# A fused graph-attention stage: selectors and one-hots made in pairs on ScalarE, and the scatter matmul moved up behind the select on TensorE

## The chip, the core and the metric

One core of one Trainium2 chip. The metric is the device time of one execution in microseconds (us). TensorE (PE; its weight loads are shown apart as PEld), VectorE (DVE), ScalarE (ACT) and GpSimd (POOL) each run their own instructions in order and wait for one another on semaphores; SyncE (SP) issues transfers.

## What is computed

Two message-passing layers over a graph of 6250 nodes and 200000 edges, which are sorted by their destination. The change lies in the first, an attention layer with 8 heads of 32:

```python
score = jnp.einsum('ehd,ehd->eh', Q[dst], K[src]) / np.sqrt(HD)
score = score + jax.nn.relu(efeat @ W1 + b1) @ W2 + b2
m = jax.ops.segment_max(score, dst, num_segments=n)
ex = jnp.exp(score - m[dst])
alpha = ex / jax.ops.segment_sum(ex, dst, num_segments=n)[dst]
out = jax.ops.segment_sum(alpha[:, :, None] * V[src], dst, num_segments=n)
```

The second layer sends `h @ weight[rel]`, gated, along the edges and adds it up by destination. It is not touched.

## The kernel before

The kernel has phases one after another: edge tables, projections to Q, K and V, the fused attention stage (`attend`, some 2430 us), the messages of the second layer, and their sums. `attend` walks through 832 steps. A step takes 256 edges (two per partition) against one block of 128 nodes. Four steps are a quad, the unit of the edge network (784 steps have edges for it, so 196 quads); sixteen are a chunk, the unit of the softmax.

Every engine runs its own list of slots (`body`, one pass of 32 slots unrolled, `u` the slot in it and `s` the step). The order inside a slot is the order in which the engine issues, and nothing reorders it. Slot `s` holds work of several steps: the query part of step `s` or a few ahead, and the value part of a step 21 or 22 behind (`LATE = R + 5`), since the softmax of a whole chunk lies between.

ScalarE in a slot (L1118 on): `measure(s + 3)` and `pick(s + 3)` make a step's selector, a 0/1 matrix of node by edge, as Relu(1 - Abs(node - dst)), 256 columns in bf16. `measure_dst(s - LATE)` and `hot(s - LATE)` make the transposed one-hot of edge by node in two halves of 128 columns. Between them stand the takes out of PSUM for the edge network: `take_ef` and `take_mlp` in the first slot of a quad, `take_hidden` in its second and fourth. In the sixth slot of a chunk `weights` takes two exponentials.

TensorE in a slot (L1221 on): `select(s + 1)`, six matmuls of 256 columns in bf16 that fetch Q by the selector into `p_q`; in the first slots of a chunk one part of the softmax chain of the chunk before (`score`, `up`, `down`, `turn_drop`, in slots 0, 2, 4 and 5); a part of the edge network (`hidden` in the first and third slot of a quad, 64 rows of weights; `mlp_out` in the second and fourth, 32 columns of weights; `turn_ef` after it in the fourth); and last `add_up(s - LATE - 1)`, fp32 matmuls of 264 columns by the one-hot into `sums`.

VectorE in a slot: `dot(s)` (prod from `p_q` and the gathered keys, then a reduction), in slots 0 to 4 of a chunk the scans and joins of the softmax chain (`forward` needs score, `carry` needs up, `drop` needs down), `weigh(s - LATE)` (values times weights; for one step of each chunk on GpSimd), and `add(s - LATE - 1)`, which needs that step's add_up. GpSimd issues two gathers for a step, which wait for the prod of four steps before.

Three couplings tie the lists: `select` waits for the prod two steps back (`p_q` has two buffers), `add_up` for its step's weigh, its one-hot and the add two steps back (`sums` has two), and `pick` and `hot` for the buffers they write (`PICKS = 4`, `HOTS2 = 2`).

Of the kernel before, what the change touches and what calls it, by code (L numbers as in the profile page):

```python
# [14 lines left out]
BF16 = mybir.dt.bfloat16  # L15
I32 = mybir.dt.int32
ALU = mybir.AluOpType
ACT = mybir.ActivationFunctionType
# [776 lines left out]
PICKS = 4  # L795
POOLED = (R - 1,)
OWN = [r for r in range(R) if r not in POOLED]
HOTS2 = 2
PASSES = STEPS // SLOTS
QUADS = SLOTS // U  # L800
LANES = 4
# [8 lines left out]
def attend(nc, t, q, att, edge_attr, w1, b1, w2, b2, kv_d, mlp_d, dstrow_d, pens_d, line_d, src_d):  # L810
    ctx, sb, ps, sem = phase(nc)
    RH = R * H
    with ctx:
# [6 lines left out]
        hid = sb("hid", [P, 2, U, P])  # L820
        mlp = sb("mlp", [P, P, 2])
        dsts = sb("dsts", [P, 2, U, 2 * P], BF16)
        far_node = sb("far_node", [P, 2 * P], BF16)
        pickT = sb("pickT", [P, PICKS, 2 * P], BF16)
        far_dst = sb("far_dst", [P, 2, P])
        onehot = sb("onehot", [P, HOTS2, 2, P])
        idx = sb("idx", [P, 2, 2 * R], I32)
        rows = sb("kv_rows", [P, LANES, 2, LANE])
# [114 lines left out]
        def _(sp):  # L943
            def load_dsts(m, x):
                if not (isinstance(m, int) and m < 2):
                    sp.wait_ge(pick_ready, U * (m - 1))
                four = dstrow_d[bass.ds(U * m, U), :].rearrange("(a s) e -> a (s e)", a=1)
                sp.dma_start(dsts[:, x, :, :].rearrange("p s e -> p (s e)"), four.to_broadcast([P, 2 * P * U])).then_inc(dsts_in[x], 16)

# [108 lines left out]
        @block.scalar  # L1058
        def _(act):
            def take_ef(m):  # L1060
                act.wait_ge(ef_turned, m + 1)
                nc.scalar.activation(efT[:, :, :], p_hid[0][:, :].rearrange("p (g e) -> p g e", g=U), ACT.Copy).then_inc(efT_ready, 1)  # L1062

            def take_hidden(m, half):
                act.wait_ge(hid_done[half], m + 1)
                for k in range(2):
                    nc.scalar.activation(hid[:, k, :, :], p_hid[k][:, :].rearrange("p (g e) -> p g e", g=U), ACT.Relu,  # L1067
                                         bias=b1s[:, half:half + 1]).then_inc(hid_ready[half], 1)

            def take_mlp(m):  # L1070
                act.wait_ge(mlp_done, m + 1)
                if not first(m):
                    act.wait_ge(mlp_stored, 16 * m)
                nc.scalar.activation(mlp[:, :, :].rearrange("r p k -> r k p"),
                                     p_mlp[:, 0:2 * P].rearrange("r (k p) -> r k p", k=2),
                                     ACT.Identity, bias=b2s[:, :]).then_inc(mlp_taken, 1)

            def measure(s, x, u, n):

                if u == 0:  # L1080
                    act.wait_ge(dsts_in[x], 16 * (n + 1))
                if not first(s):
                    act.wait_ge(pick_ready, s)
                nc.scalar.activation(far_node[:, :], dsts[:, x, u, :], ACT.Abs, scale=-1.0, bias=t["node"][:, 0:1]).then_inc(far_ready, 1)

            def pick(s, u):
                act.wait_ge(far_ready, s + 1)
                if not (isinstance(s, int) and s < PICKS):
                    act.wait_ge(q_done, s + 1 - PICKS)
                nc.scalar.activation(pickT[:, u, :], far_node[:, :], ACT.Relu, scale=-1.0,  # L1090
                                     bias=t["one"][:, 0:1]).then_inc(pick_ready, 1)

            def measure_dst(s):
                if not first(s):
                    act.wait_ge(hot_ready, s)
                for k in range(2):
                    nc.scalar.activation(far_dst[:, k, :], t["iota"][:, :], ACT.Abs, scale=-1.0,  # L1097
                                         bias=t["dst"][:, bass.ds(2 * s + k, 1)]).then_inc(fard_ready, 1)

            def hot(s, x):  # L1100
                act.wait_ge(fard_ready, 2 * s + 2)
                if not (isinstance(s, int) and s < HOTS2):
                    act.wait_ge(summed, s + 1 - HOTS2)
                nc.scalar.activation(onehot[:, x, :, :], far_dst[:, :, :], ACT.Relu, scale=-1.0,  # L1104
                                     bias=t["one"][:, 0:1]).then_inc(hot_ready, 1)

            def weights(c, x):
                act.wait_ge(drop_turned, c + 1)
                if not first(c):
                    act.wait_ge(scaled, c)  # L1110
                nc.scalar.activation(scale[:, :], p_scale, ACT.Exp).then_inc(scale_ready, 1)
                if not (isinstance(c, int) and c < 2):
                    act.wait_ge(weighed, len(OWN) * (c - 1))
                    act.wait_ge(pooled, len(POOLED) * (c - 1))
                nc.scalar.activation(wgt[:, x, :, :, :].rearrange("p k r h -> p k (r h)"),  # L1115
                                     p_back.rearrange("p (k e) -> p k e", k=2), ACT.Exp).then_inc(wgt_ready, 1)

            def body(i):  # L1118
                for u in range(SLOTS):
                    s = SLOTS * i + u  # L1120
                    m = QUADS * i + u // U
                    c = 2 * i + u // R - 1
                    if is_step(s + 3):
                        measure(s + 3, (u + 3) // U % 2, (u + 3) % U, QUADS // 2 * i + (u + 3) // (2 * U))
                    if is_step(s - LATE):
                        measure_dst(s - LATE)
                    if u % U == 0 and is_quad(m + 1):
                        take_ef(m + 1)
                    if u % U == 0 and is_quad(m):
                        take_mlp(m)  # L1130
                    if u % U == 1 and is_quad(m + 1):
                        take_hidden(m + 1, 0)
                    if u % U == 3 and is_quad(m + 1):
                        take_hidden(m + 1, 1)
                    if is_step(s + 3):
                        pick(s + 3, (u + 3) % PICKS)
                    if is_step(s - LATE):
                        hot(s - LATE, (u - LATE) % HOTS2)
                    if u % R == 5 and is_chunk(c):
                        weights(c, (u // R - 1) % 2)  # L1140

            for s in range(3):
                measure(s, 0, s, 0)
                pick(s, s)
            act.wait_ge(w_in, WIN)
            take_ef(0)
            take_hidden(0, 0)
            take_hidden(0, 1)
            passes(act, body)

        @block.tensor
        def _(pe):
# [22 lines left out]
                    last.then_inc(mlp_done, 1)  # L1175

            def select(s, u, b):
                pe.wait_ge(pick_ready, s + 1)
                if not (isinstance(s, int) and s < 2):
                    pe.wait_ge(prod_done, s - 1)  # L1180
                for k in range(2):
                    for part in range(3):
                        last = nc.tensor.matmul(p_q[u % 2][:, k * D:(k + 1) * D], pickT[:, u % PICKS, k * P:(k + 1) * P],  # L1183
                                                q[:, bass.ds(b, 1), part * D:(part + 1) * D].rearrange("p b d -> p (b d)"),
                                                start=(part == 0), stop=(part == 2))
                last.then_inc(q_done, 1)
# [28 lines left out]
                last.then_inc(drop_turned, 1)  # L1215

            def add_up(s, u, c):
                pe.wait_ge(hot_ready, s + 1)
                if u % R in POOLED:
                    pe.wait_ge(pooled, len(POOLED) * c + POOLED.index(u % R) + 1)  # L1220
                else:  # L1221
                    pe.wait_ge(weighed, len(OWN) * c + OWN.index(u % R) + 1)
                if not (isinstance(s, int) and s < 2):
                    pe.wait_ge(added, s - 1)
                for k in range(2):
                    last = nc.tensor.matmul(sums[u % 2][:, 0:KV - D], onehot[:, u % HOTS2, k, :], values(u % SLOTS)[:, k, :],  # L1226
                                            start=(k == 0), stop=(k == 1))
                last.then_inc(summed, 1)

            def body(i):  # L1230
                for u in range(SLOTS):
# [3 lines left out]
                    if is_step(s + 1):  # L1235
                        if u == 0 or (u + 1) % LOADS == 0:
                            ahead = load_four(nc, pe, t["block"], s if u == 0 else s + 1, 0, BLOCKS - 1)
                        select(s + 1, u + 1, ahead[(u + 1) % LOADS])
                    if is_chunk(c):
                        if u % R == 0:  # L1240
                            score(c, (u // R - 1) % 2)
# [14 lines left out]
                            mlp_out(m + 1, 1)  # L1256
                    if u % U == 3 and is_quad(m + 2):
                        turn_ef(m + 2)
                    if is_step(s - LATE - 1):
                        add_up(s - LATE - 1, u - LATE - 1, 2 * i + (u - LATE - 1) // R)  # L1260

            select(0, 0, block_of(nc, pe, t, 0))
            pe.wait_ge(w_in, WIN)
# [644 lines left out]
```

## Time and profile before

| | |
|---|---|
| median of 3 runs | 5421.86 us (5421.21 to 5422.06) |
| the profiled execution | 5423.78 us, of which the span (first to last instruction) is 5422.0 |
| busy, share of the span | PE 86%, DVE 61%, ACT 61%, POOL 62% |
| fused stage | from about 213 to 2647 us, granted clock 1.00 in nearly all of it |
| 500 to 1000 us (in the stage) | PE 486.0, DVE 466.9, ACT 460.2, POOL 387.9 busy of 500; DMA 0.84 |

A timeline row gives the start and the length of one instruction or of a run of equal ones, then engine, line, operation, output and inputs; in brackets, how long its engine stood idle before it and what ended that. A matmul's end is modelled and overlaps the next, so on PE the distance between two starts tells more than the lengths. A slot and a chunk are found by their first select (L1183); the chunk read below starts at 1515.08.

### The profile page before, as it was taken

To read this page: it belongs to the slowest core of one execution; us is meant where nothing else is said; L and a number is where in the kernel's file an instruction comes from. 1 tells how busy PE (TensorE), PEld (TensorE's weight loads), DVE (VectorE), ACT (ScalarE), POOL (GpSimd) and SP (SyncE) were. 2 spreads that over 40 slices of the span, in tenths; PEclk is the share of its full clock that TensorE was granted. 3 is DMA by queue.
4 is the path that set the end of the run, shared out by engine and by line. 5 is a ranking of instruction groups with operands and counts; after the bars stand their busy time and mean duration, and the time that the engine had idled before them with its cause. 6 is when DMAs were issued, how large, how long until landed. Compare 5 with 4: busy or idle time off the path is not lost. (4 is left out here: it accounts for less than half of the span.)

```text
span 5422.0 us, 89845 instructions
## 1 busy us (share of the span) xinstructions
PE 4659.5 (86%) x20748; PEld 2708.1 (50%) x20749; DVE 3311.3 (61%) x7106; ACT 3304.8 (61%) x7926; POOL 3379.6 (62%) x3364
## 2 busy tenths in 40 slices
PE   8899999999999999998899999777777777676766
PEld 5455555555555555554444444344444444444443
DVE  6489999999999999999633333333333333333334
ACT  3499999999999999997544444333333333333333
POOL 0277777777777777777200000477777777777776
PEclk9899999999999999999999999766666667777677
DMA  4588888888888888887444443333333333333334
GB/s 140 157 247 244 242 243 243 240 245 241 245 242 242 244 243 245 242 241 225 133 140 143 141 140 140 123 105 106 105 105 105 105 106 105 105 105 105 105 105 142
DMA packets 542017, 932.63 MB, mean 172 GB/s; under 512 B 102705, under 2 KB 351631, under 8 KB 541712
## 3 DMA queue, kind: packets, MB, share of 16 engines
q0 software_dynamic: 208384, 648.75, 40.9%
q1 hardware_dynamic: 333328, 280.23, 16.9%
q8 instruction: 141, 2.31, 0.2%
q14 instruction: 164, 1.34, 0.1%
HBM read 795.82 MB, written 132.87 MB: 171 GB/s over the span
## 5 line engine op out<-in xcount | busy, mean ns | idle before, releaser
L1033 POOL DMA_INDIRECT kv_rows<-kv_d,idx x1664 | 1790.3, 1076 | 550.0 <-issue 395.0
L1828 PE MATMUL m_sums<-m_rows,m_oh 128*128 x3328 | 1389.7, 566 | 589.6 <-ACT m_rows L1808 514.8
L1765 POOL DMA_INDIRECT m_rows<-msg_d,m_idx x1568 | 1486.5, 948 | 507.4 <-issue 472.8
L1808 ACT ACTIVATE m_rows<-m_rows,m_norm 128x256 f32<-128x256 f32 x1568 | 710.8, 500 | 1267.0 <-DMA m_rows<-msg_d,m_idx 1267.0
L1828 PEld LDWEIGHTS m_sums<-m_rows,m_oh 128*128 128x128 f32 x3328 | 836.6, 275 | 1142.9 <-issue 1019.9
L1850 DVE TENSOR_TENSOR agg<-agg,m_sums 128x256 f32 x832 | 350.3, 421 | 1296.1 <-PE m_sums L1828 1292.5
L1226 PE MATMUL sums<-kv_rows,onehot 128*128 128x264 f32 x3328 | 942.3, 406 | 29.1 <-issue 20.9
L1226 PEld LDWEIGHTS sums<-kv_rows,onehot 128*128 128x128 f32 x3328 | 565.9, 190 | 467.5 <-issue 260.3
L1698 PE MATMUL p_m<-wr,h1T 128*128 128x512 f32 x1568 | 710.8, 596 | 0.0
L1183 PE MATMUL p_q<-shelf,pickT 128*128 x4992 | 688.4, 274 | 21.3 <-ACT pickT L1090 10.1
L1279 DVE TENSOR_TENSOR prod<-p_q,kv_rows 128x512 f32<-128x512 f32 x832 | 566.8, 681 | 54.6 <-DMA kv_rows<-kv_d,idx 30.7
L1183 PEld LDWEIGHTS p_q<-shelf,pickT 128*128 128x128 bf16 x4992 | 479.1, 98 | 228.4 <-issue 74.3
L1284 DVE TENSOR_REDUCE dots<-prod 128x16 f32<-128x512 f32 x832 | 570.6, 686 | 28.8
L1067 ACT ACTIVATE hid<-p_hid,b1s 128x512 f32<-128x512 f32 x784 | 494.8, 682 | 144.4 <-PE p_hid L1163 144.3
L1365 DVE TENSOR_TENSOR kv_rows<-kv_rows,wgt 128x528 f32<-128x528 f32 x780 | 580.9, 745 | 2.6 <-ACT wgt L1115 2.6
L1097 ACT ACTIVATE far_dst<-t_iota,t_dst 128x128 f32<-128x128 f32 x1664 | 569.8, 393 | 0.8
L1539 POOL TENSOR_TENSOR x_res<-x_res,bos 128x256 f32<-128x256 f32 x49 | 35.6, 726 | 751.0 <-DMA x_res<-in_x_dram 723.7
L1381 DVE SCALAR_TENSOR_TENSOR shelf<-shelf,t_keep,sums 128x264 f32 x832 | 402.4, 484 | 102.3 <-PE sums L1226 91.3
L1586 DVE TENSOR_SCALAR msg<-p_m,gate 128x256 f32<-128x256 f32 x392 | 171.6, 479 | 460.2 <-PE p_m L1698 457.5
L1104 ACT ACTIVATE onehot<-far_dst,t_one 128x256 f32<-128x256 f32 x832 | 419.9, 505 | 47.8 <-PE sums L1226 46.5
L1163 PE MATMUL p_hid<-efT,w1s 64*128 64x512 f32 x1568 | 446.0, 646 | 0.8 <-ACT efT L1062 0.8
L1698 PEld LDWEIGHTS p_m<-wr,h1T 128*128 128x128 f32 x1568 | 287.5, 191 | 285.8 <-issue 283.4
(194 smaller groups left out, 4003.2 us busy)
## 6 DMA issues: line engine op xcount, KB each, us to landing
msg_d<-msg SPq DMA_DIRECT2D x196, 512.0 KB
dsts<-dstrow_d SPq DMA_DIRECT2D x208, 256.0 KB
ef_raw<-in_edge_attr_dram SPq DMA_DIRECT2D x195, 256.0 KB
kv_rows<-kv_d,idx POOLq DMA_INDIRECT x1664, 4.2
m_rows<-msg_d,m_idx POOLq DMA_INDIRECT x1568, 2.7
kv_d<-kvo SPq DMA_DIRECT2D x49, 260.0 KB, 2.1
pens<-pens_d SPq DMA_DIRECT2D x52, 192.5 KB
emlp<-mlp_d SPq DMA_DIRECT2D x52, 128.0 KB
```

What stands on the lines that cost most here:

```text
L1033: pool.indirect_dma_start(rows[:, lane, k, a:a + KV], None, kv_d[:, :], bass.IndirectOffsetOnAxis(idx[:, half, c:c + 1], 0)).then_inc(gath ...
L1067: nc.scalar.activation(hid[:, k, :, :], p_hid[k][:, :].rearrange("p (g e) -> p g e", g=U), ACT.Relu, bias=b1s[:, half:half + 1]).then_inc( ...
L1097: nc.scalar.activation(far_dst[:, k, :], t["iota"][:, :], ACT.Abs, scale=-1.0, bias=t["dst"][:, bass.ds(2 * s + k, 1)]).then_inc(fard_read ...
L1183: last = nc.tensor.matmul(p_q[u % 2][:, k * D:(k + 1) * D], pickT[:, u % PICKS, k * P:(k + 1) * P], q[:, bass.ds(b, 1), part * D:(part + 1 ...
L1226: last = nc.tensor.matmul(sums[u % 2][:, 0:KV - D], onehot[:, u % HOTS2, k, :], values(u % SLOTS)[:, k, :], start=(k == 0), stop=(k == 1))
L1279: nc.vector.tensor_tensor(prod[:, :, :], p_q[u % 2][:, :].rearrange("p (k d) -> p k d", k=2), keys(u), ALU.mult).then_inc(prod_done, 1)
L1284: nc.vector.tensor_reduce(dots[:, x, :, u % R, :], prod[:, :, :].rearrange("p k (h c) -> p k h c", h=H), AX.X, ALU.add).then_inc(dots_done, 1)
L1365: nc.vector.tensor_tensor(v, v, wgt[:, x, :, u % R, :].unsqueeze(3).to_broadcast([P, 2, H, HD1]), ALU.mult).then_inc(weighed, 1)
L1698: last = nc.tensor.matmul(p_m[c % 4][:, :], hT[:, s, half, :], wr[:, half, 2 * c:2 * c + 2, :], start=(half == 0), stop=(half == 1))
L1765: pool.indirect_dma_start(rows[:, u, k, :], None, msg_d[:, :], bass.IndirectOffsetOnAxis(idx[:, u // HALF, c:c + 1], 0)).then_inc(gathered ...
L1808: last = nc.scalar.activation(rows[:, u, k, :], rows[:, u, k, :], ACT.Copy, scale=norm[:, bass.ds(2 * g + k, 1)])
L1828: last = nc.tensor.matmul(sums[u % BANKS][:, 0:D], onehot[:, u % HOTS, k, :], rows[:, bass.ds(slot, 1), k, :].rearrange("p a d -> p (a d)" ...
```

## The change

ScalarE makes selectors and one-hots for two steps at a time. `select_pair(s + 2)` stands in even slots: one Abs of 512 columns and, right behind it, one Relu of 512. In odd slots four distance passes of 128 stand first and one Relu of 512 behind them (`hot`). The takes of the edge network and of the MLP come after these. `far_node`, `far_dst` and `onehot` hold twice as much (`HOTS2 = 4`). The semaphores `pick_ready` and `hot_ready` count pairs, and all that waits on them is adapted, the dsts load of SyncE among them. On TensorE `add_up` moves from the slot's end to right behind `select`, ahead of the softmax parts and of the edge network.

```diff
-HOTS2 = 2
+HOTS2 = 4
...
-                    sp.wait_ge(pick_ready, U * (m - 1))
+                    sp.wait_ge(pick_ready, U * (m - 1) // 2)
...
+            def select_pair(s):
+                m, u, n = s // U, s % U, s // 2
                 if u == 0:
+                    act.wait_ge(dsts_in[m % 2], 16 * (m // 2 + 1))
+                wait(act, pick_ready, n)
+                nc.scalar.activation(far_node[:, :, :], dsts[:, m % 2, u:u + 2, :], ACT.Abs, scale=-1.0,
+                                     bias=t["node"][:, 0:1]).then_inc(far_ready, 1)
+                act.wait_ge(far_ready, n + 1)
+                wait(act, q_done, s + 2 - PICKS)
+                nc.scalar.activation(pickT[:, s % PICKS:s % PICKS + 2, :], far_node[:, :, :], ACT.Relu, scale=-1.0,
                                      bias=t["one"][:, 0:1]).then_inc(pick_ready, 1)
...
             def measure_dst(s):
+                wait(act, hot_ready, s // 2)
+                for k in range(4):
...
+            def hot(s):
+                act.wait_ge(fard_ready, 2 * s + 4)
+                wait(act, summed, s + 2 - HOTS2)
+                nc.scalar.activation(onehot[:, s % HOTS2:s % HOTS2 + 2, :, :].rearrange("p s k n -> p (s k) n"), far_dst[:, :, :],
+                                     ACT.Relu, scale=-1.0, bias=t["one"][:, 0:1]).then_inc(hot_ready, 1)
...
-                    if is_step(s + 3):
-                        measure(s + 3, (u + 3) // U % 2, (u + 3) % U, QUADS // 2 * i + (u + 3) // (2 * U))
-                    if is_step(s - LATE):
+                    if u % 2 == 1 and is_step(s - LATE):
                         measure_dst(s - LATE)
+                    if u % 2 == 0 and is_step(s + 2):
+                        select_pair(s + 2)
+                    if u % 2 == 1 and is_step(s - LATE):
+                        hot(s - LATE)
                     if u % U == 0 and is_quad(m + 1):
                         take_ef(m + 1)
...
-                    if is_step(s + 3):
-                        pick(s + 3, (u + 3) % PICKS)
-                    if is_step(s - LATE):
-                        hot(s - LATE, (u - LATE) % HOTS2)
...
                         select(s + 1, u + 1, ahead[(u + 1) % LOADS])
+                    if is_step(s - LATE - 1):
+                        add_up(s - LATE - 1, u - LATE - 1, 2 * i + (u - LATE - 1) // R)
                     if is_chunk(c):
...
-                    if is_step(s - LATE - 1):
-                        add_up(s - LATE - 1, u - LATE - 1, 2 * i + (u - LATE - 1) // R)
```

## Rows read from the trace of the kernel before

**Rows 1.** Windows: one chunk. Stretch, length, then busy us of PE, PEld, DVE, ACT, POOL.

```profile
1515.08:1560.93 45.85, 44.86 (x287) 27.03 (x286) 42.98 (x82) 42.41 (x107) 35.99 (x34) 1.00 0.84 243
```

**Rows 2.** Timeline, PE, two quads. Columns: start us, length us, engine, line, operation.

```profile
1539.70 0.82 PE L1183 MATMUL p_q<-shelf,pickT 128*128 x6
...
1544.81 0.82 PE L1183 MATMUL p_q<-shelf,pickT 128*128 x6
1545.56 1.13 PE L1163 MATMUL p_hid<-efT,w1s 64*128 64x512 f32 x4
1546.62 1.16 PE L1226 MATMUL sums<-kv_rows,onehot 128*128 128x264 f32 x4
1547.61 0.82 PE L1183 MATMUL p_q<-shelf,pickT 128*128 x6
...
1548.93 0.66 PE L1156 MATMUL p_hid<-t_ident,ef_raw 128*128 128x128 f32 x4
1549.42 1.06 PE L1226 MATMUL sums<-kv_rows,onehot 128*128 128x264 f32 x4
1550.32 0.82 PE L1183 MATMUL p_q<-shelf,pickT 128*128 x6
```

**Rows 3.** Timeline, DVE: slot 0, the first newly weighted step, an ordinary slot.

```profile
1517.15 0.69 DVE L1292 TENSOR_TENSOR_SCAN fwd<-pens,p_soft 128x256 f32<-128x256 bf16 x1
1517.76 1.36 DVE L1365 TENSOR_TENSOR kv_rows<-kv_rows,wgt 128x528 f32<-128x528 f32 x1
...
1533.71 0.70 DVE L1365 TENSOR_TENSOR kv_rows<-kv_rows,wgt 128x528 f32<-128x528 f32 x1
...
1543.22 0.68 DVE L1279 TENSOR_TENSOR prod<-p_q,kv_rows 128x512 f32<-128x512 f32 x1
...
1545.55 0.68 DVE L1279 TENSOR_TENSOR prod<-p_q,kv_rows 128x512 f32<-128x512 f32 x1
```

**Rows 4.** Timeline, PE: slot 0 and the two waits of the chunk.

```profile
1515.08 0.82 PE L1183 MATMUL p_q<-shelf,pickT 128*128 x6
1515.74 0.61 PE L1195 MATMUL p_soft<-t_ident,dots 128*128 128x128 f32 x4
...
1516.71 1.13 PE L1163 MATMUL p_hid<-efT,w1s 64*128 64x512 f32 x4
...
1528.29 0.19 PE L1207 MATMUL p_soft<-t_ident,before 1*128 1x1 f32 x1 [0.34 <-DVE fall L1338]
...
1532.22 0.48 PE L1214 MATMUL p_soft<-t_ident,fwd 128*128 128x128 f32 x2 [0.64 <-DVE fwd L1359]
```

**Rows 5.** Timeline, ACT, in the same two quads.

```profile
1543.62 0.51 ACT L1084 ACTIVATE far_node<-dsts,t_node 128x256 bf16<-128x256 bf16 x1
1544.02 0.70 ACT L1097 ACTIVATE far_dst<-t_iota,t_dst 128x128 f32<-128x128 f32 x2
1544.60 0.51 ACT L1090 ACTIVATE pickT<-far_node,t_one 128x256 bf16<-128x256 bf16 x1
...
1546.74 1.27 ACT L1067 ACTIVATE hid<-p_hid,b1s 128x512 f32<-128x512 f32 x2 [0.17 <-PE p_hid L1163]
...
1549.68 0.58 ACT L1062 ACTIVATE efT<-p_hid 128x512 f32<-128x512 f32 x1
...
1550.52 0.50 ACT L1090 ACTIVATE pickT<-far_node,t_one 128x256 bf16<-128x256 bf16 x1
```

**Rows 6.** Timeline, ACT, the stage's start: a Relu right behind its Abs.

```profile
214.41 0.51 ACT L1084 ACTIVATE far_node<-dsts,t_node 128x256 bf16<-128x256 bf16 x1 [7.19 <-DMA dsts<-dstrow_d]
214.95 0.51 ACT L1090 ACTIVATE pickT<-far_node,t_one 128x256 bf16<-128x256 bf16 x1
```

**Rows 7.** Timeline, PE, near the stage's end: a select from standstill.

```profile
2563.34 0.85 PE L1183 MATMUL p_q<-shelf,pickT 128*128 x6 [0.65 <-DVE prod L1279]
```

**Rows 8.** Timeline, POOL: its weigh in slot 0.

```profile
1517.46 1.08 POOL L1039 TENSOR_TENSOR kv_rows<-kv_rows,wgt 128x528 f32<-128x528 f32 x1
```

**Rows 9.** Groups by line, 300 to 2300 us: busy us, mean ns, then idle before.

```profile
L1365 DVE TENSOR_TENSOR kv_rows<-kv_rows,wgt 128x528 f32<-128x528 f32 x652 | 484.1, 742 | 0.0
```

More of the change, by code:

```diff
@@ L822, in attend @@
         dsts = sb("dsts", [P, 2, U, 2 * P], BF16)
-        far_node = sb("far_node", [P, 2 * P], BF16)
+        far_node = sb("far_node", [P, 2, 2 * P], BF16)
         pickT = sb("pickT", [P, PICKS, 2 * P], BF16)
-        far_dst = sb("far_dst", [P, 2, P])
+        far_dst = sb("far_dst", [P, 4, P])
         onehot = sb("onehot", [P, HOTS2, 2, P])
@@ L1076, in take_mlp @@
                                      ACT.Identity, bias=b2s[:, :]).then_inc(mlp_taken, 1)
-            def measure(s, x, u, n):
+            def select_pair(s):
+                m, u, n = s // U, s % U, s // 2
                 if u == 0:
[L1081 to L1090, printed above, removed]
+                    act.wait_ge(dsts_in[m % 2], 16 * (m // 2 + 1))
+                wait(act, pick_ready, n)
+                nc.scalar.activation(far_node[:, :, :], dsts[:, m % 2, u:u + 2, :], ACT.Abs, scale=-1.0,
+                                     bias=t["node"][:, 0:1]).then_inc(far_ready, 1)
@@ L1091, in pick @@
+                act.wait_ge(far_ready, n + 1)
+                wait(act, q_done, s + 2 - PICKS)
+                nc.scalar.activation(pickT[:, s % PICKS:s % PICKS + 2, :], far_node[:, :, :], ACT.Relu, scale=-1.0,
                                      bias=t["one"][:, 0:1]).then_inc(pick_ready, 1)
             def measure_dst(s):
-                if not first(s):
-                    act.wait_ge(hot_ready, s)
-                for k in range(2):
+                wait(act, hot_ready, s // 2)
+                for k in range(4):
@@ L1097, in measure_dst @@
                     nc.scalar.activation(far_dst[:, k, :], t["iota"][:, :], ACT.Abs, scale=-1.0,
[L1098 to L1105, printed above, removed]
+                                         bias=t["dst"][:, 2 * s + k:2 * s + k + 1]).then_inc(fard_ready, 1)
@@ L1134, in body @@
                         take_hidden(m + 1, 1)
-                    if is_step(s + 3):
-                        pick(s + 3, (u + 3) % PICKS)
-                    if is_step(s - LATE):
-                        hot(s - LATE, (u - LATE) % HOTS2)
                     if u % R == 5 and is_chunk(c):
                         weights(c, (u // R - 1) % 2)
-            for s in range(3):
-                measure(s, 0, s, 0)
-                pick(s, s)
+            select_pair(0)
             act.wait_ge(w_in, WIN)
@@ L1177, in select @@
             def select(s, u, b):
-                pe.wait_ge(pick_ready, s + 1)
+                pe.wait_ge(pick_ready, s // 2 + 1)
                 if not (isinstance(s, int) and s < 2):
@@ L1217, in add_up @@
             def add_up(s, u, c):
-                pe.wait_ge(hot_ready, s + 1)
+                pe.wait_ge(hot_ready, s // 2 + 1)
                 if u % R in POOLED:
```

## The prediction

> **What bounds the kernel now.** I read the busy shares by slice first: the stage that the change touches lies between about 213 and 2647 us, and in it TensorE, VectorE and ScalarE are all busy in nine tenths and more, so shares don't say who sets the pace. So I took one chunk of 16 steps, 45.85 us long, in which the tensor engine is busy for 44.86, VectorE 42.98, ScalarE 42.41 [rows 1], and read it instruction by instruction. What to see there is when one group of matmuls starts after another. Away from the chunk's softmax work these distances never vary: a quad of four steps takes 1550.32 - 1539.70 = 10.62 us, select (p_q) is followed by p_hid after 0.75, p_hid by add_up (sums) after 1.06, add_up by the next select after 0.99 [rows 2]. Nothing waits inside that, so TensorE itself sets the pace of those slots. VectorE could do a step in 1545.55 - 1543.22 = 2.33 us [rows 3] against TensorE's 10.62 / 4 = 2.66. In the chunk's first six slots it is the other way round: VectorE has scans and joins on top and runs without a pause, and TensorE waits for it twice. The transposes of down start at 1528.29 after a wait for fall, those of turn_drop at 1532.22 after a wait for fwd [rows 4]; the two cost about 1.5 us together (0.34 and 0.64 shown as idle, the rest hidden in the modelled ends of the matmuls before them). So a chunk is a VectorE stretch and a TensorE stretch, one behind the other.
>
> ScalarE is full in the ordinary slots but late for nobody. That decides how the first half of the change is to be valued.
>
> **Part 1, pairs on ScalarE.** Start to start, a 256-wide selector pass takes 0.40 us and two 128-wide distance passes 0.58, thus 0.29 each [rows 5]: 128 more columns cost 0.11. A 512-wide pass should then take 0.40 + 0.22 = 0.62 (estimate). Per two steps, three pairs of 0.80 become 0.62 each; but Relu now stands right behind the Abs that feeds it, which starts 0.54 instead of 0.40 after it [rows 6], so 0.14 comes back twice. Net 3 x 0.18 - 2 x 0.14 = 0.26 us per two steps, 0.52 of some 10.5 per quad. Nobody waits for it now, so I value it at nothing, provided the reordered queue is in time. The link that is nearest: from the end of turn_ef, ScalarE must do take_ef and take_mlp (1550.52 - 1549.68 = 0.84), four distance passes (1.16), the wait for the last of them (0.13), the one-hot pair (0.62) and the two hidden takes (1.27) before mlp_out can run [rows 5]. With 0.2 to wake up in front (a take starts 1546.74 - 1546.62 = 0.12 after TensorE moves on [rows 2, 5], and turn_ef ends without the gap that p_hid leaves) and 0.1 behind, 4.32 us. TensorE takes 4.40 over the same way (Part 2: a slot of 2.71, then 1.69). That cover of 0.08 is thin; if it is missed by 0.1 to 0.2, every quad loses that. The deeper buffers (four one-hots) and the dsts load, whose release still comes after the same quad, I cost at nothing: a pair is made more than a slot ahead of its use.
>
> **Part 2, add_up right behind select.** Work on the array: add_up takes 0.90 behind turn_ef and 0.99 behind p_hid; select takes 0.66 when score follows, 0.75 when p_hid follows [rows 2, 4]. So going into a group of another tile shape costs 0.09 at the end of the old one, and about 0.10 at the head of add_up, whose first weights are not loaded ahead. The new order has as many changes of shape, but the group entered from p_hid or mlp_out is select, with bf16 weights. Nothing in the trace goes from p_hid to select; the bounds are 0.03, by a select that starts from standstill (0.85 long against 0.82 [rows 7]), and 0.10, what add_up pays. I take 0.04, near the same instruction. Three add_ups of a quad save 0.10 and three selects pay 0.04: 10.62 becomes 10.44, with bounds of 10.41 and 10.62.
>
> On this the Trainium skill speaks against the change (TensorE: Matmul & The Clock Gate, The mechanism): a weight load overlaps running matmuls only if it goes to another row group. Select and add_up fill the same rows, so by that rule nothing is loaded ahead behind select either and the 0.18 is nil. The trace disagrees, as score follows select after 0.66, six matmuls at 0.11 and no gap [rows 4].
>
> **Part 3, the softmax chain.** Count from the start of slot 0's select, 1515.08. Now score leaves after 0.66 and the forward scan runs at 2.07 [rows 3, 4]. In the new order add_up (0.90) stands before score: it starts at 1.56 and ends at 2.53, and the scan can start at about 2.83 (0.3 to arrive; 0.15 to 0.44 are the bounds, the latter from p_hid's start at 1516.71 to the scan at 1517.15). VectorE's add is now released at 1.56 + 0.3 into a slot of some 2.7 instead of behind its end; the add, the next prod and reduction are a step of 2.33 less its weigh of 0.6, so from -1.2 + 0.3 VectorE gets there at about 0.8 and stands for 2.0 us. So the VectorE stretch begins 0.76 later in the chunk. Against it stands a saving: the weigh behind the scan takes 1.36 instead of 0.70, since GpSimd's weigh at 1517.46 runs beside it [rows 3, 8]. That is once in each chunk (652 weighs at a mean of 742 ns, 43 ns over the usual 0.70, are 28 us in 44 chunks, 0.64 each [rows 9]). GpSimd paces itself by VectorE's products, which come 2.7 - 1.56 = 1.1 earlier against slot 0; its weigh of 1.08 would run from 1.3 to 2.4, while VectorE stands, and the 0.66 goes. VectorE's first weigh with the new weights now starts at 1533.71, 16.56 behind the scan [rows 3]; in the new order 2.83 + 16.56 - 0.66 + 0.2 (turn_drop, now behind an add_up, and the exponentials after it) = 18.93.
>
> TensorE now waits in add_up instead of in down and turn_drop: behind the early add_up everything of the slot is queued (p_hid, mlp_out, turn_ef, the next select), and ScalarE's takes behind those. Laid out slot by slot from the distances above, add_up waits for VectorE's weigh some 0.7 in slot 2, 0.4 in slots 3 and 4, and 0.2 in slot 6 (estimates), 1.7 in place of 1.5. The last one sets the time, as TensorE gets there at about 19.5: 18.93 + 0.70 + 0.15 = 19.78 for slot 6's add_up, then 0.98 (0.90 from a standstill), 0.09 and p_hid's 1.06: slot 7 starts at 21.91 and takes 2.75, slot 8 starts at 24.66. It now starts at 1539.70 - 1515.08 = 24.62. So the VectorE stretch ends where it ended.
>
> **The sum.** +0.04 for slots 0 to 7; slots 8 to 15 are two quads, -0.36; 45.85 becomes 45.53. I round to -0.3, for the thin cover of Part 1. There are 49 chunks with the edge network in them; in the last three VectorE is alone the bound and the order changes nothing. 49 x -0.3 = -15 us. The profiled execution took 5423.8 (span 5422.0 plus 1.8 around it), the median is 5421.9; from the median, 5407. A measurement here can tell some 0.2%, 11 us, from no change, so this is a small gain near that edge.
>
> **Rivals.**
> (a) The saving at the shape changes doesn't come, or ScalarE gives it back. For: no row shows p_hid followed by select, and the cover is 0.08. Against: select's weights load in half the time of add_up's, and ScalarE has 0.5 us more per quad. If both ends meet at 10.62, +0.04 per chunk, 5424; halfway 5416. Within the bound either way. If nothing is loaded ahead behind select at all, the quad stays at 10.62 too, 5424 again. That is the case of the rule above from the Trainium skill (TensorE: Matmul & The Clock Gate, The mechanism).
> (b) Slower: GpSimd's weigh stays beside VectorE's. One place, the weigh of slot 0; price 0.66 per chunk. It happens if GpSimd's weigh starts later than about 2.4 after slot 0's select, which is where it stands now (1517.46 is 2.38 [rows 8]), so if GpSimd follows TensorE's pace or its own gathers instead of the products. Then 45.85 - 0.3 + 0.66 = 46.2, +0.36 x 49 = +18 us, 5440. Against it speaks that VectorE would have been standing for over a microsecond.
> (c) The change does more: select costs nothing extra behind p_hid, and score reaches the scan in 0.15. -0.2 more per quad pair and stretch, some -0.65 per chunk, -32 us, 5390.
> (d) It doesn't do what it says, as ScalarE was no bound: the pairs alone give nothing. That is inside the forecast; all the gain is in the order on TensorE.
>
> **How the numbers follow.** Forecast 5390 to 5411: 0.50. (a) 5411 to 5432: 0.24, of which 0.08 is the case that nothing is loaded ahead. (b) and whatever else stretches the chain in slots 0 to 6: 0.22. (c) 5390 and less: 0.04. Faster by over 0.2% 0.54, within 0.24, slower 0.22. The range runs from 5388 to 5440: below is (c), above what is left of (b).
>
> **What would show it.** Right: select to add_up 0.66 with no gap; add_up to p_hid 0.98; a quad at 10.4 to 10.5 from slot 8 on; VectorE idle some 2 us before each forward scan; no weigh of 1.36 in slot 0; TensorE's waits for fall and fwd gone and waits of add_up for VectorE's weigh in their place; ScalarE's share down to some 87% in the stage. Wrong: waits of mlp_out for hid in every quad (Part 1's cover), a select of 0.75 and more behind p_hid, or chunk times that grow in slots 0 to 6 because the late score is not paid back.

## The result and the profile after

The changed kernel takes 5429.81 us, the median of 20 runs (5422.33 to 5444.24), the kernel before 5421.31 (20 runs, 5416.78 to 5432.29). The ratio is 1.0014, with a 95% interval of 1.0008 to 1.0021: slower by 0.14%. That is inside the 0.2% that I had called no change, but on the other side of it. I forecast 15 us less, and 8.5 more came. The profiled execution after took 5432.4 (span 5430.6).

Most of what the prediction laid out happened, and it still gained nothing. First the places that were foreseen. This is the timeline of slot 0 of a chunk after the change (start us, length us, engine, line, operation, idle before and what ended it); select is now L1174, add_up L1217, score L1186 and L1188, the forward scan L1283, VectorE's weigh L1356, and GpSimd's weigh a TENSOR_TENSOR on POOL:

```profile
1374.04 0.82 PE L1174 MATMUL p_q<-shelf,pickT 128*128 x6
...
1374.69 1.06 PE L1217 MATMUL sums<-kv_rows,onehot 128*128 128x264 f32 x4
...
1375.58 0.61 PE L1186 MATMUL p_soft<-t_ident,dots 128*128 128x128 f32 x4
...
1376.36 1.09 POOL L1039 TENSOR_TENSOR kv_rows<-kv_rows,wgt 128x528 f32<-128x528 f32 x1
...
1376.99 0.69 DVE L1283 TENSOR_TENSOR_SCAN fwd<-pens,p_soft 128x256 f32<-128x256 bf16 x1 [1.24 <-PE p_soft L1188]
1377.60 0.74 DVE L1356 TENSOR_TENSOR kv_rows<-kv_rows,wgt 128x528 f32<-128x528 f32 x1
```

Add_up follows select after 0.65 without a gap, the scan starts 1376.99 - 1374.04 = 2.95 behind select (forecast 2.83), GpSimd's weigh ends at 1377.45, before VectorE's starts, and the weigh behind the scan takes 0.74 and no longer 1.36 [rows 3]. TensorE's waits for fall and fwd [rows 4] are gone, and add_up waits in their place. From TensorE's timeline, with the selects that begin slots 8 and 12 and the next chunk:

```profile
1381.55 1.13 PE L1217 MATMUL sums<-kv_rows,onehot 128*128 128x264 f32 x4 [0.64 <-issue]
...
1384.94 1.13 PE L1217 MATMUL sums<-kv_rows,onehot 128*128 128x264 f32 x4 [0.23 <-issue]
...
1388.07 1.13 PE L1217 MATMUL sums<-kv_rows,onehot 128*128 128x264 f32 x4 [0.18 <-issue]
...
1398.74 0.82 PE L1174 MATMUL p_q<-shelf,pickT 128*128 x6
...
1409.12 0.82 PE L1174 MATMUL p_q<-shelf,pickT 128*128 x6
...
1420.03 0.82 PE L1174 MATMUL p_q<-shelf,pickT 128*128 x6
```

Slot 8 starts 1398.74 - 1374.04 = 24.70 behind slot 0 (forecast 24.66), and slots 8 to 11 take 10.38 (forecast 10.44, before 10.62 [rows 2]). Then it goes wrong: slots 12 to 15 take 10.91, where they took 1560.93 - 1550.32 = 10.61 [rows 1, 2]. The windows of the chunk, of its two last quads and of 6 us in between (stretch, length, busy us and instructions of PE, PEld, DVE, ACT, POOL, then granted clock, DMA share, GB/s) show VectorE with idle time in the second quad, and the transfers at full load just before it:

```profile
1374.04:1420.03 45.99, 44.73 (x288) 26.33 (x286) 42.03 (x82) 39.82 (x83) 32.86 (x33) 1.00 0.84 242
1398.74:1409.12 10.38, 10.38 (x70) 6.16 (x68) 9.98 (x18) 9.92 (x21) 7.82 (x9) 1.00 0.87 251
1409.12:1420.03 10.91, 10.70 (x70) 6.12 (x68) 9.16 (x17) 9.81 (x21) 7.63 (x8) 1.00 0.83 244
...
1404.00:1407.00 3.00, 3.00 (x19) 1.74 (x18) 2.96 (x6) 2.71 (x7) 2.39 (x3) 1.00 1.07 318
1407.00:1410.00 3.00, 3.00 (x26) 2.08 (x24) 1.82 (x4) 2.80 (x6) 2.21 (x3) 1.00 0.99 315
```

What VectorE waits for stands in the timeline of SyncE's queue (SPq), GpSimd and VectorE:

```profile
1399.95 0.47 SPq L967 DMA_DIRECT2D mlp_d<-mlp  x1
...
1400.47 0.58 SPq L948 DMA_DIRECT2D dsts<-dstrow_d  x1
1401.10 0.44 SPq L963 DMA_DIRECT2D ef_raw<-in_edge_attr_dram  x1
1401.38 0.95 POOL L1033 DMA_INDIRECT kv_rows<-kv_d,idx  x1 [0.30 <-issue]
1401.58 0.50 SPq L971 DMA_DIRECT2D shift<-line_d  x1
...
1402.13 0.59 SPq L974 DMA_DIRECT2D pens<-pens_d  x1
1402.62 0.95 POOL L1033 DMA_INDIRECT kv_rows<-kv_d,idx  x1 [0.30 <-DVE prod L1270]
...
1406.32 0.68 DVE L1270 TENSOR_TENSOR prod<-p_q,kv_rows 128x512 f32<-128x512 f32 x1
...
1410.73 0.69 DVE L1270 TENSOR_TENSOR prod<-p_q,kv_rows 128x512 f32<-128x512 f32 x1 [1.61 <-DMA kv_rows<-kv_d,idx]
```

SyncE issues the loads of dsts (256 KB), ef_raw (256 KB) and pens (192.5 KB) within 1.7 us, and of the two gathers of step 12 (counted in order, two to a step) one goes out in the middle of it and one right behind. Prod of step 12 comes for its rows 1410.73 - 1403.57 = 7.16 after the end of the second issue and 8.60 after the issue of pens, and has to wait. Prod of step 11 needed its rows 1406.32 - 1401.07 = 5.25 after its second gather (1400.12, 0.95 long) and found them there. Before, the burst has the same loads:

```profile
1542.16 1.09 POOL L1033 DMA_INDIRECT kv_rows<-kv_d,idx  x1 [0.30 <-issue]
1542.22 0.58 SPq L974 DMA_DIRECT2D pens<-pens_d  x1
...
1543.57 0.95 POOL L1033 DMA_INDIRECT kv_rows<-kv_d,idx  x1 [0.31 <-issue]
...
1551.03 0.68 DVE L1279 TENSOR_TENSOR prod<-p_q,kv_rows 128x512 f32<-128x512 f32 x1
```

There VectorE, held to TensorE's pace, came 8.81 after the issue of pens and had nothing to wait for. The kept traces also record when the pieces of each transfer complete, and the last piece of a step's second gather tells when its rows were there. For step 12, as medians of the 44 chunks between 300 and 2300 us (VectorE is ready when the instruction ahead of prod ends):

| | before | after |
|---|---|---|
| rows there, behind the issue of pens | 8.05 us | 8.34 us |
| VectorE ready for them, behind the issue of pens | 8.81 us | 6.64 us |
| rows there, behind the issue of the second gather | 6.66 us | 7.82 us |
| VectorE ready for them, behind the issue of the second gather | 7.47 us | 6.14 us |

So VectorE had only 0.76 to spare before (median of the differences), and two things take more than that: it comes 1.3 sooner behind the gather, and the rows come 1.2 later, since the gather now goes out 0.49 behind pens instead of 1.34. Prod of step 12 waits in 42 of the 44 chunks, and in each of them it starts 0.08 after that last piece, so it is the gather that ends the wait. The burst itself also stands later against TensorE: SyncE first stores the MLP's output, and the mlp_out that makes it stands behind an add_up now and starts 1398.74 - 1397.68 = 1.06 ahead of slot 8, before 1539.70 - 1537.74 = 1.96. Summed over the stage (groups by line, 300 to 2300 us: busy, mean ns, then idle before and what ended it), first prod and the forward scan after the change, then prod before it:

```profile
L1270 DVE TENSOR_TENSOR prod<-p_q,kv_rows 128x512 f32<-128x512 f32 x694 | 472.5, 681 | 82.9 <-DMA kv_rows<-kv_d,idx 42.0 <-PE p_q L1174 22.8 <-issue 17.8
...
L1283 DVE TENSOR_TENSOR_SCAN fwd<-pens,p_soft 128x256 f32<-128x256 bf16 x44 | 30.2, 686 | 56.8 <-PE p_soft L1188 56.8
```

```profile
L1279 DVE TENSOR_TENSOR prod<-p_q,kv_rows 128x512 f32<-128x512 f32 x696 | 474.0, 681 | 7.4 <-DMA kv_rows<-kv_d,idx 6.4 <-PE p_q L1183 0.5
```

(82.9 - 7.4) / 44 = 1.7 us of prod's waits have been added per chunk, and 72 of the 82.9 stand before step 12. The row after the change puts parts of them down to select and to issue; the 0.08 above says that they end with the gather too. That the burst is what makes the gather late was an argument until the runs below.

The second place is the stage's end. From the last score to the last sums TensorE needed 2613.96 to 2644.55 + 2.02, 32.6 us, and now 2615.84 to 2650.98 + 3.11, 38.3. After, from TensorE's and VectorE's timelines and from the windows:

```profile
2613.09 2.10 PE L1217 MATMUL sums<-kv_rows,onehot 128*128 128x264 f32 x4 [0.50 <-issue]
2614.99 1.06 PE L1186 MATMUL p_soft<-t_ident,dots 128*128 128x128 f32 x4
2615.84 1.06 PE L1188 MATMUL p_soft<-emlp,place 128*128 128x256 f32 x2
2617.27 0.69 DVE L1283 TENSOR_TENSOR_SCAN fwd<-pens,p_soft 128x256 f32<-128x256 bf16 x1 [3.88 <-PE p_soft L1188]
...
2650.98 3.11 PE L1217 MATMUL sums<-kv_rows,onehot 128*128 128x264 f32 x12 [0.26 <-issue]
...
2620.00:2630.00 10.00, 7.66 (x19) 4.99 (x20) 5.16 (x17) 2.60 (x6) 0.00 (x0) 0.52 0.00 0
2630.00:2640.00 10.00, 8.41 (x24) 5.55 (x23) 7.54 (x15) 5.82 (x17) 1.59 (x1) 0.63 0.01 2
```

Before:

```profile
2613.96 1.06 PE L1197 MATMUL p_soft<-emlp,place 128*128 128x256 f32 x2
...
2644.55 2.02 PE L1226 MATMUL sums<-kv_rows,onehot 128*128 128x264 f32 x8 [0.33 <-DVE kv_rows L1365]
...
2620.00:2630.00 10.00, 6.82 (x29) 4.46 (x29) 9.00 (x23) 6.96 (x19) 1.60 (x1) 1.00 0.01 2
2630.00:2640.00 10.00, 8.67 (x34) 5.49 (x33) 8.58 (x17) 9.24 (x24) 0.00 (x0) 1.00 0.00 2
```

No edge network is left there to fill the slots. An add_up of 2.10 now stands before the last score, and the scan waits 3.88. In both kernels the granted clock is at the lower of its levels (1.2 of 2.4 GHz) from about 2610 to 2617 us, behind 1.7 us in which TensorE stood idle; after the change it is there again from 2620 to 2637 (0.52 and 0.63 in the two windows), behind another 1.8 idle, where it was full before. So of the span's +8.6 us, the drain is +5.7 and the 51 chunks from the first score (273.11 before, 270.67 after) to the last are +4.3 (the 48 behind the first score +2.4, a mean chunk of 46.04 for 45.99); the first score comes 2.4 earlier, and 1.1 lies behind the last sums (5422.0 - 2646.6 against 5430.6 - 2654.1, rounded).

### The profile page after: what moved, and what is told of

The parts are those of the page before. It is cut to its first block and busy times, and to the rows that moved or that the text cites. A ratio compares the mean times of both kernels' runs of the same rounds, so it can differ in the third digit from the quotient of the medians.

```text
span 5430.6 us, 87767 instructions
## 1 busy us (share of the span) xinstructions
PE 4658.6 (86%) x20748; PEld 2682.3 (49%) x20749; DVE 3264.7 (60%) x7106; ACT 3157.4 (58%) x6678; POOL 3260.2 (60%) x3364
## 5 line engine op out<-in xcount | busy, mean ns | idle before, releaser
L1033 POOL DMA_INDIRECT kv_rows<-kv_d,idx x1664 | 1669.6, 1003 | 670.5 <-issue 360.9
L1217 PE MATMUL sums<-kv_rows,onehot 128*128 128x264 f32 x3328 | 913.7, 398 | 98.6 <-issue 88.6
L1174 PE MATMUL p_q<-shelf,pickT 128*128 x4992 | 692.1, 275 | 25.6 <-DVE prod L1270 13.6
L1217 PEld LDWEIGHTS sums<-kv_rows,onehot 128*128 128x128 f32 x3328 | 570.8, 191 | 250.5 <-issue 171.0
L1174 PEld LDWEIGHTS p_q<-shelf,pickT 128*128 128x128 bf16 x4992 | 436.8, 98 | 465.7 <-issue 421.3
L1356 DVE TENSOR_TENSOR kv_rows<-kv_rows,wgt 128x528 f32<-128x528 f32 x780 | 553.7, 710 | 4.8 <-ACT wgt L1110 2.7
L1093 ACT ACTIVATE far_dst<-t_iota,t_dst 128x128 f32<-128x128 f32 x1664 | 525.4, 390 | 0.3
L1530 POOL TENSOR_TENSOR x_res<-x_res,bos 128x256 f32<-128x256 f32 x49 | 35.6, 726 | 751.7 <-DMA x_res<-in_x_dram 723.3
L1619 ACT ACTIVATE msg<-p_m,gate 128x256 f32<-128x256 f32 x392 | 164.0, 470 | 331.7 <-PE p_m L1689 330.1
## 6 DMA issues: line engine op xcount, KB each, us to landing
pens<-pens_d SPq DMA_DIRECT2D x52, 192.5 KB
```

The lines of the kernel that those rows point to most:

```text
L1033: pool.indirect_dma_start(rows[:, lane, k, a:a + KV], None, kv_d[:, :], bass.IndirectOffsetOnAxis(idx[:, half, c:c + 1], 0)).then_inc(gath ...
L1356: nc.vector.tensor_tensor(v, v, wgt[:, x, :, u % R, :].unsqueeze(3).to_broadcast([P, 2, H, HD1]), ALU.mult).then_inc(weighed, 1)
```

## The experiments

Theory A: the burst of SyncE at slot 8 delays the gather of step 12, and VectorE, now ahead, waits for it; that eats what the quads gain. Rivals: B, the later score costs more than I had worked out, whatever the gathers do; C, GpSimd can't issue gathers faster than 2.5 us per step, and VectorE at 2.33 must run into it anywhere. A fourth theory, D, is about the drain. None of the eight kernels leaves out anything of the computation. The kernel before was timed with them: 5419.95 beside the first experiment, the two halves alone and add_up's place alone, 5420.65 beside the other four.

**The chunk's loads (shift, pens, line) moved a quad forward in the changed kernel**, away from the loads of dsts and ef_raw in slot 8. In SyncE's body:

```diff
-                    if v % U == U - 2 and is_chunk(c):
+                    if v % U == U - 3 and is_chunk(c):
                         load_chunk(c)
```

> The changed kernel, but SyncE issues the chunk's loads (shift, pens, line: load_chunk) one quad earlier, in slots 4 to 7, so that the 192.5 KB of pens no longer stand right behind a dsts and an ef load. Theory A (the gather of step 12 lands late because pens, dsts and ef are issued together at slot 8, and VectorE's prod of step 12 waits about 1.7 us in each chunk for it): that wait falls below 0.5 us, chunks go from a median near 45.9 to about 45.4 us, and the time to about 5405, 0.4 to 0.5% under the changed kernel. Rival C (GpSimd's own issue rate of 2.5 us a step is what VectorE at 2.33 runs into, whatever the loads do): the wait moves to another slot and stays at 1.2 to 1.8 us, time within 5 us of the changed kernel's 5429.

It took 5403.37 us, ratio 0.9970 (0.9959 to 0.9981). 48 chunks, from the first score to the 49th, took 2450.36 - 270.04 = 2180.3, against 2480.64 - 270.67 = 2210.0 in the changed kernel and 2480.67 - 273.11 = 2207.6 before. Prod and the scan:

```profile
L1270 DVE TENSOR_TENSOR prod<-p_q,kv_rows 128x512 f32<-128x512 f32 x704 | 480.2, 682 | 20.3 <-issue 11.3 <-DMA kv_rows<-kv_d,idx 7.4
...
L1283 DVE TENSOR_TENSOR_SCAN fwd<-pens,p_soft 128x256 f32<-128x256 bf16 x44 | 30.2, 687 | 77.2 <-PE p_soft L1188 77.2
```

Prod's waits fall from 82.9 to 20.3 and the chunks become regular, most of them 45.36 to 45.46. The rows of step 12 are there 6.10 after the issue of their second gather instead of 7.82, and VectorE, ready 6.16 after it, just meets them (0.08 to spare, medians). C falls: the gathers' rate is as it was. A holds. With the burst out of the way the forecast for the whole (5407) is nearly met, in part by luck: the 48 chunks of this trace take 27 us less than before, for some 15 in the forecast, and the drain takes 37.7 instead of 32.6.

**The same edit in the kernel before**, as a control.

> Control: the kernel before, with only the chunk's loads (shift, pens, line) issued one quad earlier. Theory A: there VectorE comes to step 12 6.5 us after its gather was issued, late enough for the slow landing, so nothing is to be gained: chunks of 45.83 us, time within 5 us of 5420. If the early loads are worth 20 us by themselves, whatever the order on TensorE, this comes out near 5400 and theory A's account of the changed kernel falls.

5419.25 us, ratio 0.9998 (0.9989 to 1.0007), with chunks of 45.83. The rows of step 12 now have 2.57 us to spare instead of 0.76, and early loads are worth nothing by themselves that can be told; the 26 us that they bring to the changed kernel come from its own wait.

**The same loads moved a quad back**, to slots 12 to 15 (`U - 2` becomes `U - 1` in the changed kernel).

> The changed kernel with the chunk's loads one quad later instead, in slots 12 to 15, where they stand with the emlp, dsts and ef loads. Theory A: the wait of prod goes with the loads, away from step 12 to the steps 15 to 1 behind the new place, 1 to 2 us or more there; the time doesn't fall to that of e1 and is 5415 to 5440. Rival C (GpSimd's rate): the wait stays at step 12.

5662.22 us, ratio 1.0442 (1.0426 to 1.0458). The mechanism of the loss is another than I expected. Prod's waits are nearly gone (6.8 in all), which speaks for A, but place (L1336) now stands for shift. Groups by line, then rows of one chunk from SyncE's and VectorE's timelines:

```profile
L1270 DVE TENSOR_TENSOR prod<-p_q,kv_rows 128x512 f32<-128x512 f32 x630 | 429.6, 682 | 6.8 <-issue 5.0 <-PE p_q L1174 0.9 <-DMA kv_rows<-kv_d,idx 0.4
...
L1336 DVE SCALAR_TENSOR_TENSOR place<-shift,t_node,less_head 128x128 f32<-128x128 f32 x39 | 27.0, 693 | 179.1 <-DMA shift<-line_d 179.1
...
1434.35 0.36 SPq L982 DMA_DIRECT2D emlp<-mlp_d  x1
...
1435.71 0.50 SPq L971 DMA_DIRECT2D shift<-line_d  x1
...
1443.40 0.64 DVE L1336 SCALAR_TENSOR_TENSOR place<-shift,t_node,less_head 128x128 f32<-128x128 f32 x1 [4.72 <-DMA shift<-line_d]
```

Shift is issued right behind the loads of emlp, dsts and ef_raw and is used 7.7 us later, after a wait of 4.72. This kernel is 232 us behind the changed one. Place waits 179.1 / 39 = 4.6 per chunk, 225 us in 49 chunks, but the two aren't one: the forward scan waits 1.0 more per chunk (2.3), prod 1.7 less, and score's matmuls take 411 ns in the mean instead of 274, as TensorE's granted clock falls while it waits 3.6 itself (0.67 from 1440 to 1450). The loads can move forward here, not back.

**The ScalarE half alone**: add_up back at the end of the slot, the pairs left as they are.

```diff
-                    if is_step(s - LATE - 1):
-                        add_up(s - LATE - 1, u - LATE - 1, 2 * i + (u - LATE - 1) // R)
                     if is_chunk(c):
...
                         turn_ef(m + 2)
+                    if is_step(s - LATE - 1):
+                        add_up(s - LATE - 1, u - LATE - 1, 2 * i + (u - LATE - 1) // R)
```

> ScalarE's half of the change alone: pairs, four one-hots, takes behind them; TensorE keeps add_up at the slot's end. By my reading ScalarE held up nobody, so theory A expects chunks of 45.83 us, as before, and a time within 5 us of the kernel before (5421). If the pairs cost or give anything by themselves, chunks differ from 45.83 in every period.

5421.35 us, ratio 1.0005 (0.9996 to 1.0014), chunks of 45.83 as before. The pairs free ScalarE (432.68 us busy between 500 and 1000, 460.17 before) and nobody waits for it. **The TensorE half alone**: the same block moved the other way in the kernel before.

> TensorE's half alone: the kernel before with add_up right behind select, selectors and one-hots made step by step with two one-hot buffers. Theory A: all of the change's effect is here, so the same wait of prod for the gather at step 12 (1.5 to 2 us), the same wait of the forward scan for score (1.2 us) and the same late end of the stage; time 5425 to 5435. If the full ScalarE queue is late for the earlier add_up (two one-hot buffers, takes between), quads of 10.4 us don't appear and it is slower, 5440 or more.

5438.04 us, ratio 1.0034 (1.0021 to 1.0048): a loss that can be told from none, and 3 us above the range that I expected. A quad takes 10.36 us here (select at 1406.58 and 1416.94), so the quad's gain is the order's alone, and so is the wait:

```profile
L1279 DVE TENSOR_TENSOR prod<-p_q,kv_rows 128x512 f32<-128x512 f32 x690 | 470.5, 682 | 94.1 <-issue 50.5 <-PE p_q L1183 28.8 <-DMA kv_rows<-kv_d,idx 14.2
```

Prod of step 12 waits in 42 of 44 chunks here too. The drain takes 34.9 us, so of its 5.7 only 2.3 are there. With the pairs on top the loss is 8 us smaller (the two intervals just touch), and prod's waits are 11 us smaller (82.9). Why the pairs shorten them stays open.

**Add_up behind the softmax part instead of ahead of it**, in the changed kernel, its load burst where it was:

```diff
-                    if is_step(s - LATE - 1):
-                        add_up(s - LATE - 1, u - LATE - 1, 2 * i + (u - LATE - 1) // R)
                     if is_chunk(c):
...
                             turn_drop(c)
+                    if is_step(s - LATE - 1):
+                        add_up(s - LATE - 1, u - LATE - 1, 2 * i + (u - LATE - 1) // R)
                     if is_quad(m + 1):
```

> The changed kernel with add_up behind the chunk's softmax part (score, up, down, turn_drop) and ahead of the edge network; slots without such a part are as in the changed kernel. Theory D (the late end of the stage, 5.7 us, comes from score standing behind an add_up in the last chunk while TensorE's granted clock is at half): the stretch from the last score to the last sums is again about 33 us instead of 38, 5 us off the time. Theory B (score's delay behind add_up starts VectorE's stretch late and is what costs the chunks): the forward scan's wait goes and chunks fall by up to 0.7 us, time about 5390. Theory A: the forward scan's wait of 1.2 us goes, but VectorE then reaches step 12 sooner and waits there longer by about as much; chunks stay within 0.3 us of 45.9, time 5415 to 5425.

5394.22 us, ratio 0.9950 (0.9937 to 0.9964), better than I expected by A. Score leaves right behind select again, and add_up still stands ahead of the edge network:

```profile
L1270 DVE TENSOR_TENSOR prod<-p_q,kv_rows 128x512 f32<-128x512 f32 x702 | 478.9, 682 | 85.4 <-DMA kv_rows<-kv_d,idx 54.9 <-issue 19.5 <-PE p_q L1174 10.7
...
L1283 DVE TENSOR_TENSOR_SCAN fwd<-pens,p_soft 128x256 f32<-128x256 bf16 x44 | 30.2, 687 | 21.9 <-PE p_soft L1188 21.7 <-issue 0.2
```

The scan's wait falls from 56.8 to 21.9, prod's stays (85.4). So A is not all: B's cost is there as well, beside it. 6.5 us of the gain lie in the drain, 31.8 here. The edit also puts add_up behind up, down and turn_drop, so how much of the gain is score's alone isn't shown. **Both edits together** settle whether the two costs are separate.

> The changed kernel with both: add_up behind the softmax part, and the chunk's loads one quad earlier. If the two costs are separate (score's delay in slot 0, the late gather in slot 12), the chunk loses both: 44.5 to 44.9 us, time 5365 to 5380. If GpSimd's 2.5 us a step becomes the bound once both are gone, chunks stop near 45.2 and the time near 5390.

5361.06 us, ratio 0.9898 (0.9883 to 0.9913): faster than both kernels, and 4 us below the range that I expected. Against the changed kernel the early loads bring 26.4 us, the place of add_up 35.6, the two together 68.8, so neither takes from the other (the 7 over the sum of 62 lie within the intervals). It is 1.3% below the changed kernel. The 48 chunks take 2420.30 - 272.16 = 2148.1, 59.5 less than before, the most frequent of them about 44.55:

```profile
L1270 DVE TENSOR_TENSOR prod<-p_q,kv_rows 128x512 f32<-128x512 f32 x714 | 486.9, 682 | 11.3 <-DMA kv_rows<-kv_d,idx 5.6 <-issue 4.1 <-PE p_q L1174 0.8
...
L1283 DVE TENSOR_TENSOR_SCAN fwd<-pens,p_soft 128x256 f32<-128x256 bf16 x45 | 30.9, 687 | 49.5 <-PE p_soft L1188 49.2 <-issue 0.2
```

Against the first experiment (45.4), the chunk is 0.85 shorter, about the length of an add_up ahead of score (0.89 in the timeline of slot 0); this is a comparison of lengths and no test of score alone.

**The drain alone**: the early loads, and only in the slots behind the last step add_up behind the softmax part (the first condition becomes `is_step(s - LATE - 1) and is_step(s)`, a second block under `... and not is_step(s)` stands where the fourth experiment has it).

> As e1 (changed kernel, loads one quad earlier), and in the slots behind the last step, where no select stands any more, add_up goes behind the softmax part. Only the last chunk differs from e1. Theory D: the stretch from the last score to the last sums goes from 37.7 us to 32 to 33, and the time from 5403 to about 5398; chunks stay at 45.4. If the late end has another cause, 5403 stays.

5397.58 us, ratio 0.9960 (0.9947 to 0.9974), 5.8 below the first experiment. Its drain takes 32.6 us against 37.7 there, and from 2590 to 2600, behind the last score, the clock is full. This kernel's window, then that of the first experiment:

```profile
2590.00:2600.00 10.00, 7.16 (x30) 4.45 (x29) 9.01 (x25) 5.46 (x16) 1.60 (x1) 1.00 0.00 0
```

```profile
2590.00:2600.00 10.00, 7.57 (x20) 4.55 (x18) 5.94 (x18) 1.20 (x4) 0.00 (x0) 0.50 0.00 0
```

D holds: the order costs some 5 to 6 us in the last chunk. How much of that is the add_up ahead of each part and how much the clock that stays low, no run here tells apart.

## Why the prediction was wrong

**The step that failed** is in the sum: "slots 8 to 15 are two quads, -0.36". I had taken the quad's length from TensorE alone. It holds for slots 8 to 11 (-0.24), and in slots 12 to 15 the gather of step 12 sets the end (+0.30). With +0.08 in slots 0 to 7 that is +0.14 in the chunk shown, 45.99 against 45.85. The sum lacked a term for the rows that VectorE waits for when it gets ahead of TensorE: the wait of prod for its gather stood at nothing, and it came to 1.7 us per chunk, some 26 us of the whole. Part 3 says in so many words that products come 1.1 earlier, and draws only the good from it, the weigh that doesn't collide. The row that would have told is in the trace of before: prod at 1551.03 is 6.51 behind the end of its second gather while DMA share is 1.05 and 0.96 from 1545 to 1551 (322 and 319 GB/s). From the distance alone one can't tell how late those rows land, since nobody waits; the completions in the same trace tell it: 0.76 us ahead of VectorE in the median chunk. So VectorE couldn't come 1.1 earlier without a wait of some 0.3 per chunk (estimate, 1.1 - 0.76), which alone takes the gain of 0.32. That the gather would land 1.2 later too, because the burst moves towards it, wasn't seen either.

The engines' sharing bears on a rule of the Trainium skill (DMA: Bandwidth & Descriptors, Queues, rings and completion order): each engine takes turns between the queues it has work for, a packet at a time. By that a gather isn't queued behind the whole burst, but shares the engines with it. The traces agree in so far as the pieces of step 12's gathers complete from 1406.02 to 1410.65, most of it while the share is 0.99 to 1.07; the last comes 8.03 us after the issue of the second gather, where step 10's takes 3.7 in the median chunk. Whether it is turns or bytes that delay it no run here tells apart.

**"In the last three [chunks] ... the order changes nothing"** failed too. It was thought of VectorE's busy time; the order there puts an add_up ahead of the last score, TensorE's clock falls to its lower level a second time, and 5 to 6 us are lost (the experiment on the drain alone).

**Part 3's balance came out as forecast.** It set a late scan (+0.76) against the collision of the weighs (-0.66), and slot 8 came out at 24.70 for a forecast of 24.66, so the miss isn't here. But the two hang together only in part. Weighs of over 0.9 us stand in 41 of 44 chunks before and in 4 after. With add_up behind the softmax part they are back in 33 of 44, with the early loads besides in 12 of 45 (mean 477.5 / 670 = 713 ns, near the 705 of the changed kernel, 459.6 / 652), and both kernels are faster all the same. Add_up's place ahead of the softmax part was a cost of some 0.85 per chunk that I had let stand as paid for.

**The scan's wait** is 1.24 in the chunk shown and 56.8 / 44 = 1.3 in the mean, for a forecast of 2.0: VectorE comes to it late from its own wait at step 12. With the loads a quad earlier it is 77.2 / 44 = 1.75 in the mean, 2.0 in the median chunk.

**Right were** the quad (10.38 for 10.44, with select behind p_hid nearly free), select to add_up without a gap, Part 1 (nothing from ScalarE, and its thin cover of 0.08 held: TensorE's rows show no idle time ahead of mlp_out), and add_up's waits of 0.64, 0.23 and 0.18 in place of those of down and turn_drop. By the rule of rival (a) on weight loads, from the Trainium skill (TensorE: Matmul & The Clock Gate, The mechanism), the quad would have stayed at 10.62; the trace disagrees with 10.38, and 10.36 with the order alone. The same section of the Trainium skill names a second case, weights that go to the background buffer, which that rule leaves out.

**The rivals.** (a) and (b) fell: quads did get shorter, and no weigh of 1.36 is left in slot 0 of the chunk shown (4 long ones in 44 chunks). (c) described the quads, not the time. (d) was right on ScalarE. The case that came wasn't among them: a wait that takes the place of the one removed, at another engine, from a transfer issued by a third.

## What to carry to other kernels

When a change lets one engine get ahead, look up every input that it takes at the new time, and for each transfer read how long after its issue it was taken so far: where nobody waits, that distance is only a bound on the landing, and beside a burst of loads there may be little slack left (0.76 us here). Look too at what sets off the burst, since the change can move it. Then move the burst into a stretch where its consumers are late anyway. And an operation that is put ahead of the head of a dependent chain cost about its own length here, even though a collision elsewhere went away; behind the chain's part, ahead of the filler work, it kept its gain.

## What the runs showed of the hardware

Some 700 KB of loads (dsts, ef_raw, pens) issued within 1.7 us went with a DMA share of 0.96 to 1.07 (315 to 322 GB/s) for some 6 us. The rows of a gather issued among them were there 6.7 us after the issue of its second half before the change, 7.8 after it, and 6.1 with pens a quad earlier; those of step 10, ahead of the burst, took 3.7 in all three (medians over the chunks). A load of 8 KB issued by SyncE right behind 640 KB of its own loads was used 7.7 us after its issue, after a wait of 4.7. TensorE's granted clock in the drain depended on where one add_up stood: 0.50 to 0.63 in three windows of 10 us with add_up ahead of score, 1.00 with it behind, and the sums of 1.13 us took 2.10 at the lower level. On ScalarE a pass of 512 columns takes 0.72 us, where two passes of 256 took 0.51 each; start to start that is 0.63 against 0.80, or 0.75 where a Relu follows the Abs that feeds it.
